# Graph layer kernel: adjacency with neighbouring column blocks interleaved, and one order of work for all engines

### Which function is being tuned?

```python
# layer 0
d_inv_sqrt = (jnp.sum(adj, axis=-1) + 1e-05) ** (-0.5)
adj_norm = d_inv_sqrt[..., :, None] * adj * d_inv_sqrt[..., None, :]
support = jnp.einsum('bni,io->bno', x, weight)
x = _layernorm(x + jnp.einsum('bnm,bmo->bno', adj_norm, support) + bias, axis=-1)
# layer 1
agg = epsilon * x + jnp.einsum('bnm,bmd->bnd', adj, x)
h = jnp.einsum('bnd,dh->bnh', agg, W1) + b1
h = jax.nn.silu(_rmsnorm(h, rms_weight))
out = jnp.einsum('bnh,hd->bnd', h, W2) + b2
x = _layernorm(x + out, axis=-1)
```

### What was edited?

The adjacency is laid out by the host so that two neighbouring column blocks are interleaved element by element: the tile in SBUF is (8 pairs, 128, 2) where it was (16, 128). Every reader of it now steps through it by two elements, and the degree reduction runs over pairs and sides. All 16 tiles use the one reduction; the adding by halves is gone. The features of the first product come in five loads where there were eight, and the five loads of constants are one. The list of direct float32 products has 42 entries where it had 60, over other (k, t); 12 of the 16 support tiles are scaled to a float32 copy where 6 were. The units of layer 0 are cut in 45 pieces where they were 31. The calls of all engines stand in a new order through both layers, layer 1 included; the helpers that ran over several blocks are cut into one call a block. Shown are the layouts, the degree path and parts of TensorE's list; the other engines' lists are changed likewise.

```diff
-DEG_STEPS = ((0,), (1,), (2,), (3,), (4,), (5,), (6, 7), (8, 9), (10, 11), (12, 13), (14, 15))
-
-
-HALVED = {0: 3, 1: 3, 2: 3, 3: 3}
-
-SCALED = (0, 1, 2, 3, 4, 5)
-
-POOL_S_LO = (0, 1, 2, 3, 4, 5)
+DEG_STEPS = ((0,), (1,), (2,), (3,), (4,), (5,), (6, 7), (8, 9), (10,), (11, 12), (13,), (14,), (15,))
+
+LOADS = (("xt", 0, 1), ("xt", 1, 1), ("xt", 2, 2), ("xt", 4, 2), ("xt", 6, 2), ("at", 0), ("at", 1), ("at", 2))
+
+SCALED = (0, 1, 2, 3, 4, 5, 6, 7, 8, 9, 10, 11)
+
+POOL_S_LO = (0, 1, 2, 3, 4, 5, 6, 8, 10)
 
 DIRECT = [
-    (0, 0), (1, 0), (2, 0), (0, 1), (1, 1), (3, 0), (2, 1), (3, 1), (0, 2), (1, 2), (2, 2), (3, 2),
-    (4, 0), (4, 1), (5, 0), (5, 1), (4, 2), (5, 2), (0, 3), (1, 3), (2, 3), (3, 3), (4, 3), (5, 3),
-    (6, 0), (6, 1), (0, 4), (1, 4), (2, 4), (3, 4), (4, 4), (5, 4), (7, 0), (7, 1), (6, 2), (7, 2),
-    (6, 3), (0, 5), (1, 5), (2, 5), (3, 5), (4, 5), (5, 5), (7, 3), (6, 4), (7, 4), (6, 5), (7, 5),
-    (8, 0), (9, 0), (8, 1), (9, 1), (8, 2), (9, 2), (8, 3), (9, 3), (8, 4), (9, 4), (8, 5), (9, 5),
+    (2, 0), (2, 1), (3, 0), (3, 1), (0, 2), (1, 2), (2, 2), (3, 2), (4, 0), (4, 1), (4, 2), (0, 3),
+    (1, 3), (2, 3), (3, 3), (5, 0), (5, 1), (4, 4), (5, 2), (4, 3), (6, 0), (6, 1), (4, 5), (6, 2),
+    (7, 2), (8, 4), (8, 5), (5, 3), (6, 3), (3, 6), (3, 7), (2, 6), (2, 7), (9, 4), (9, 5), (7, 3),
+    (8, 6), (8, 7), (9, 8), (9, 9), (8, 10), (8, 11),
...
+
+WHOLE = ((), (), (0, 1, 2), ())
+
+OUT_BANK = ((0, 1, 6, 7), (0, 1, 6, 7), (0, 1, 6, 7), (4, 5, 2, 3))
 
 
 WIDE = (0, 1)
...
-        at = sb("at", [P, NT, NT, P])
+        at = sb("at", [P, NT, UPC, P, 2])
...
-            return at[:, tiles[0]:tiles[-1] + 1, 2 * u:2 * u + 2, :].rearrange("p q t n -> p t q n")
+            return at[:, tiles[0]:tiles[-1] + 1, u, :, :].rearrange("p q n t -> p t q n")
...
-                sp.dma_start(at[:, k, :, :], adj_t[k]).then_inc(tile_in[k], 16)
-            sp.dma_start(bias_sb[:, :], bias0.to_broadcast([P, D])).then_inc(consts_in, 16)
-            sp.dma_start(eps_sb[:, :], eps.to_broadcast([P, 1])).then_inc(consts_in, 16)
-            sp.dma_start(b1_sb[:, :], b1).then_inc(consts_in, 16)
-            sp.dma_start(rms_sb[:, :], rms_w).then_inc(consts_in, 16)
-            sp.dma_start(b2_sb[:, :], b2.to_broadcast([P, D])).then_inc(consts_in, 16)
+                sp.dma_start(at[:, k, :, :, :], adj_t[k]).then_inc(tile_in[k], 16)
+            sp.dma_start(vectors_sb[:, :], vectors).then_inc(vectors_in, 16)
...
-                if k not in HALVED:
-                    dve.tensor_reduce(deg_part[:, k, :], at[:, k, :, :].rearrange("p t n -> p n t"), axis=AX.X,
-                                      op=ALU.add).then_inc(deg_parted, 1)
-                    return
-                n = list(HALVED).index(k)
-                if n >= 2:
-                    dve.wait_ge(deg_folded, step_of(list(HALVED)[n - 2]) + 1)
-                part = halves[:, n % 2, :, :]
-                count = sum(HALVED[i] - 1 for i in HALVED if i < k)
-                dve.tensor_tensor(part[:, 0:8, :], at[:, k, 0:8, :], at[:, k, 8:16, :], ALU.add).then_inc(halved, 1)
-                for level in range(1, HALVED[k]):
-                    width = 8 >> level
-                    dve.wait_ge(halved, count + level)
-                    last = dve.tensor_tensor(part[:, 0:width, :], part[:, 0:width, :], part[:, width:2 * width, :], ALU.add)
-                    last.then_inc(halved if level < HALVED[k] - 1 else deg_parted, 1)
+                dve.tensor_reduce(deg_part[:, k, :], at[:, k, :, :, :].rearrange("p u n t -> p n u t"), axis=AX.XY,
+                                  op=ALU.add).then_inc(deg_parted, 1)
...
-                    parts = parts_of(k)
-                    for i in range(parts):
-                        part = halves[:, list(HALVED).index(k) % 2, i, :] if k in HALVED else deg_part[:, k, :]
-                        last = pe.matmul(bank[DEG_BANK][:, k:k + 1], part, ones[:, 0:1], start=(i == 0),
-                                         stop=(i == parts - 1), skip_group_check=True)
+                    last = pe.matmul(bank[DEG_BANK][:, k:k + 1], deg_part[:, k, :], ones[:, 0:1], start=True, stop=True,
+                                     skip_group_check=True)
...
-                pe.matmul(bank[TILE_BANK[k]][:, half * D:(half + 1) * D], at[:, k, t, :], x1[:, t, :], start=fresh,
+                pe.matmul(bank[TILE_BANK[k]][:, half * D:(half + 1) * D], at[:, k, t // 2, :, t % 2], x1[:, t, :], start=fresh,
...
             times_w0(5)
+            fold_degrees(0)
             times_w0(6)
             times_w0(7)
-            fold_degrees(0)
             fold_degrees(1)
-            direct(0, 0)
-            direct(1, 0)
+            high(0, 2, 0)
+            low(0, 2, 0)
             direct(2, 0)
+            direct(2, 1)
             fold_degrees(2)
-            direct(0, 1)
-            direct(1, 1)
+            high(0, 2, 1)
+            low(0, 2, 1, free=True)
             direct(3, 0)
-            direct(2, 1)
             direct(3, 1)
             direct(0, 2)
             direct(1, 2)
             direct(2, 2)
+            fold_degrees(3)
             direct(3, 2)
             direct(4, 0)
             direct(4, 1)
-            fold_degrees(3)
+            direct(4, 2)
+            direct(0, 3)
+            direct(1, 3)
+            fold_degrees(4)
+            direct(2, 3)
+            direct(3, 3)
             direct(5, 0)
             direct(5, 1)
-            direct(4, 2)
+            direct(4, 4)
...
-            for c in (0, 1):
-                for u in range(UPC):
-                    aggregate2(c, u)
-            pe.wait_ge(w1_lo, 1)
-            pe.wait_ge(summed, NT)
-            times_w1(0)
-            for u in range(UPC):
-                aggregate2(2, u)
-                if u == 1:
-                    sum_squares(0)
-                if u == 2:
-                    spread_rms(0)
-            times_w1(1)
-            chunk_times_w2(0)
-            for u in range(UPC):
-                aggregate2(3, u)
-            times_w1(2)
-            chunk_times_w2(1)
-            times_w1(3)
-            chunk_times_w2(2)
-
-            pe.wait_ge(h_ready, NJ * HK)
-            pe.wait_ge(mean_ready, NJ)
-            for h in range(HK // 2):
-                for i in range(TPC):
-                    if (h, i) == (0, TPC - 1):
-                        pe.wait_ge(z_ready, NJ * HK)
-                    times_w2(3, i, [h])
-            for i in range(TPC):
-                times_w2(3, i, range(HK // 2, HK))
+            high2(0, 0)
+            low2(0, 0)
+            high2(0, 1)
+            low2(0, 1)
...
+            times_w2(2, 0, range(0, 7))
+            times_w2(2, 1, [0])
+            times_w2(2, 0, [7])
+            times_w2(2, 1, range(1, 3))
+            sum_squares(3)
+            times_w2(2, 1, range(3, 8))
+            times_w2(2, 2, [0])
+            spread_rms(3)
+            times_w2(2, 2, range(1, 8))
+            times_w2(2, 3, range(0, 8))
+            times_w2(3, 0, [0])
...
-            "adj_t": lay(adj[c].reshape(NT, P, NT, P).transpose(0, 3, 2, 1)),
+            "adj_t": lay(adj[c].reshape(NT, P, NT // 2, 2, P).transpose(0, 4, 2, 1, 3)),
```

More of the change, by code:

```diff
@@ L421, in activate, with split_w1 @@
[L421 to L430, removed]
+            def split_w1():
+                act.wait_ge(w1_in, 16)
+                act.copy(w1s[:, 0, :, :], w1_raw[:, 1, :, :]).then_inc(w1_hi, 1)
@@ L558, in _ @@
-            activate(2, *range(HK))
-            hidden(3, *range(HK))
-            for h in range(0, HK, 2):
-                activate(3, h, h + 1)
+            hidden(0, 0)
+            hidden(0, 1)
+            square(0, 0)
+            hidden(0, 2)
+            square(0, 1)
+            hidden(0, 3)
+            split_agg(1)
+            hidden(0, 4)
+            square(0, 4)
+            hidden(0, 5)
+            square(0, 5)
+            hidden(0, 6)
+            square(0, 6)
+            hidden(0, 7)
@@ new lines, in _ @@
+            square(0, 7)
+            split_hi("b", 2, 2)
+            split_hi("b", 2, 3)
+            split_hi("b", 2, 4)
+            split_hi("b", 2, 5)
+            split_hi("b", 2, 6)
+            for h in range(3):
+                activate(0, h)
+            split_hi("b", 2, 7)
+            split_s_hi(0, 0)
+            activate(0, 3)
+            split_s_hi(0, 1)
+            activate(0, 4)
+            split_s_hi(0, 2)
+            activate(0, 5)
+            split_s_hi(0, 3)
+            activate(0, 6)
@@ new lines, in _ @@
+            split_s_hi(0, 4)
+            activate(0, 7)
+            for h in range(5, 8):
+                split_s_hi(0, h)
+            split_agg(2)
+            hidden(1, 0)
+            square(1, 0)
+            hidden(1, 1)
+            square(1, 1)
+            hidden(1, 2)
+            split_hi("b", 3, 0)
+            hidden(1, 3)
+            split_hi("b", 3, 1)
+            hidden(1, 4)
+            square(1, 4)
+            hidden(1, 5)
+            square(1, 5)
```

(362 more changed lines are left out.)

941 lines of the change are left out of this document (491 added, 450 removed), and 23 rows, old and new, of tables (FIRST_UNITS, POOL_UNITS).

### What did one profiled run look like?

One profiled execution on the slowest core, in us unless ns is written; L12 is line 12 of the kernel. 1 busy time (PEld: TensorE's weight loads), 2 busy tenths in 40 slices (PEclk: granted clock), 3 DMA queues, 4 the chain that ended last, 5 costly groups with the idle time before them and its releaser, 6 DMA issues.

```text
span 319.1 us, 4354 instructions; the slowest of 8 cores (318.3 to 319.1 us)
## 1 busy us (share of the span) xinstructions
PE 304.6 (95%) x1620; PEld 264.0 (83%) x1620; DVE 225.1 (71%) x335; ACT 162.1 (51%) x246; POOL 163.5 (51%) x149
## 2 busy tenths in 40 slices
PE   4979999989999999999999989999999999999994
PEld 3868888988998888888888868888887888889993
DVE  0077999999997999994772448960259850892895
ACT  1243432444443375464725947985049492693740
POOL 1025571688979083312599993049105156069354
PEclk9998999999999999999999999999999999999998
DMA  7999999780000000026000000000000400000102
GB/s 172 335 344 337 334 346 345 218 272 0 3 1 0 2 0 2 0 77 189 0 0 0 2 0 0 2 1 0 2 0 0 164 35 0 0 3 0 68 33 99
DMA packets 7683, 27.01 MB, mean 85 GB/s; under 512 B 1136, under 2 KB 2928, under 8 KB 5360
## 3 DMA queue, kind: packets, MB, share of 16 engines
q1 hardware_dynamic: 7664, 26.75, 26.0%
HBM read 24.65 MB, written 2.10 MB: 84 GB/s over the span
## 4 chain that ended last, share of the span: by engine, by line
PE 54%; DVE 18%; POOL 13%; DMA 7%; ACT 4%; SPq 2%; issue 1%; POOLq 0%
DVE deg_part L737 13%; PE bank L1216 10%; PE bank L1182 8%; DMA at<-adj_t 7%; PE bank L1222 6%; POOL x L629 5%; PE bank L1193 5%; POOL sq L616 5%; PE bank L1284 4%; PE bank L1286 3%; PE bank L1280 3%; PE bank L1237 3%; PE bank L1235 3%; PE bank L1236 3%; PE bank L1270 2%; POOL ring_lo L274 2%
## 5 line engine op out<-in xcount | busy, mean ns | idle before, releaser
L359 ACT CAST ring_hi<-at 128x1024 fp32r<-128x1024 f32 (+2 forms) x52 | 50.3, 968 | 60.0 <-PE bank L1222 32.2
L274 POOL TENSOR_TENSOR ring_lo<-at,ring_hi 128x1024 fp32r<-128x1024 f32 (+2 forms) x20 | 43.6, 2184 | 53.1 <-ACT ring_hi L359 53.1
L274 DVE TENSOR_TENSOR ring_lo<-at,ring_hi 128x1024 fp32r<-128x1024 f32 (+2 forms) x32 | 42.4, 1329 | 20.5 <-ACT ring_hi L359 20.3
L1216 PE MATMUL bank<-ring_hi,feat 128*128 128x512 f32 x224 | 55.6, 390 | 0.0
L616 POOL TENSOR_TENSOR sq<-sq 128x512 f32<-128x512 f32 x28 | 38.4, 1373 | 31.9 <-ACT sq L419 26.5
L1216 PEld LDWEIGHTS bank<-ring_hi,feat 128*128 128x128 f32 x224 | 41.8, 188 | 8.7
L737 DVE TENSOR_REDUCE deg_part<-at 128x128 f32<-128x2048 f32 x12 | 44.9, 3793 | 1.6 <-DMA at<-adj_t 1.6
L1286 PE MATMUL bank<-w2s,s_lo 128*128 128x256 f32 x112 | 31.4, 281 | 0.0
L426 ACT ACTIVATE hid<-hid,rms_sb 128x512 f32<-128x512 f32 x32 | 21.2, 714 | 19.5 <-DVE hid L852 19.5
L1222 PE MATMUL bank<-ring_lo,feat 128*128 128x512 f32 x112 | 30.1, 390 | 0.2 <-DVE ring_lo L274 0.2
L1164 PE MATMUL bank<-x,at 128*128 128x256 f32 x120 | 28.7, 397 | 1.2 <-ACT x L377 1.2
(11 more groups left out here) (92 smaller groups left out, 570.1 us busy)
## 6 DMA issues: line engine op xcount, KB each, us to landing
at<-adj_t SPq DMA_DIRECT2D x16, 1024.0 KB, 28.9
xt_raw<-xt SPq DMA_DIRECT2D x8, 256.0 KB, 6.6
x<-x SPq DMA_DIRECT2D x4, 512.0 KB, 16.8
w_raw<-w SPq DMA_DIRECT2D x2, 1024.0 KB, 9.6
y<-x SPq DMA_DIRECT2D x6, 256.0 KB, 2.4
w_whole<-w SPq DMA_DIRECT2D x1, 1024.0 KB, 6.2
y<-x SPq DMA_DIRECT2D x4, 128.0 KB, 1.8
w_raw<-w SPq DMA_DIRECT2D x1, 256.0 KB, 2.7
```

The lines of the kernel that those rows point to most:

```text
L274: eng.tensor_tensor(ring_out(unit_lo, unit), unit_source(unit), ring_out(unit_hi, unit).bitcast(F32), ALU.subtract).then_inc(done, 1)
L359: act.copy(ring_out(unit_hi, unit), unit_source(unit)).then_inc(hi_ready, 1)
L1216: pe.matmul(agg_banks(c)[ob][:, :], feat[:, t, s, ob * P:(ob + 1) * P], hi[:, tt, :], start=(t == 0 and s == 0), stop=False)
```

### How long did it take before?

| what | value |
| --- | --- |
| time, two runs | 322.14 and 338.8 us |
| time of the profiled execution | 321.19 us |
| span of the profiled execution, slowest core | 319.1 us |
| TensorE busy | 304.6 us (95%) |
| VectorE busy | 225.1 us (71%) |
| ScalarE busy | 162.1 us (51%) |
| GpSimd busy | 163.5 us (51%) |
| DMA, share in the first seven fortieths of the span | 0.7 to 0.9 |

### What was predicted before the run?

TensorE was taken to bound the kernel, busy 304.6 of 319.1 us. Savings of 1.3 + 1.1 + 2.5 + 1 + 1, about 7 us, from 321.7 us gave 314.8 us, range 309 to 320.

### Did it help?

New time over old: 0.9815, so faster.

The changed kernel takes 0.9815 of the time before, 95% interval 0.9777 to 0.9854. Its times are 314.69 to 317.66 us (median 315.7), those of before 321.21 to 322.56 us (median 321.9). In some executions some cores ran at a lower clock; these executions and cores are left out of all numbers here.

The account below looks back on a forecast made before the run.

Parts of the forecast that it names:

- TensorE's work: Layer 0: 18 direct products turned into split ones save 1.3 us; folding without halves in the first four tiles saves 1.1 us.
- the waits of layer 0: TensorE waits 1.6 us for partial degrees, 1.2 for the first scaled support, 0.6 for the degree row; 2.5 us saved.
- 1 us of clock: After layer 0's pause the clock was 0.81 for 8 us, losing 1.5 us; 1 us counted as regained without the pause.
- waits on squares: Layer 1: waits for summed squares are 1.5 us; a finer order should give 1 us back.
- The way to slower: Step-of-two reads raise 84 direct-product instructions from 0.24 to 0.40 us, adding 13 us, about 328 us; slower had chance 0.09.

### Why was the prediction right, and where it was not?

The kernel became faster by 1.85%, about 6 us, to 315.7 us; 314.8 was forecast, with 309 to 320 as range. The interval, 1.5 to 2.2% faster, does not decide between faster by over 2%, which had a chance of 0.50, and within 2%, which had 0.41. The main cause: TensorE, which bounds the kernel, gets through layer 0 sooner. Its first product with W1 comes at 164.65 us on the median core, where it came at 169.45. The order of layer 1 adds 1.7 us: from that product to the end core 0 takes 147.6 us and not 149.3.

That gain of 4.8 us in layer 0 is not a sum of the change's parts. With the new layout alone the kernel gained 1.2 us up to that product and 0.33% of the time; with the first degrees folded early as well, 1.5 us. The new list of products and the rest of the change added the other 3.3 us on top of these two. The changed kernel with the old layout put back came 5.3 us later than the kernel before, as TensorE waited 6.7 to 8.3 us for degrees. With only the first degrees put back to their old place it came at 168.55 us and lost 3.9 us. So each part needs the others: with the new layout VectorE's reductions wait for tiles and not tiles for them, the early fold takes away a pause of 3 us ahead of TensorE's first adjacency product, and the new list has products to run then.

Point by point:

- TensorE's work was forecast to shrink by 1.3 us for 18 direct products turned into split ones and by 1.1 us for folding. Runs of one kind in the timeline give 1.4 and 0.9 us. Both sizes were about right.
- Of the waits of layer 0, 3.4 us on the slowest core, 2.5 were to go, and 1 us of clock. That core saved 1.7 us of waits and, as an estimate from clocks of 0.97 and 0.81 in two stretches of 8 us that rose to 1.00, 1.8 us of clock: the sum was near, the split was not. Over all cores the waits fell by 1.2 to 3.5 us. The three cores that had shown a low clock before saved 1.2 to 2.0 us of waits and 1.8 of clock; the others had waited longer instead and saved 2.3 to 3.5. (The new wait for a split, below, is not counted here.)
- The step that failed is where these savings were to come from. The forecast gave the new list of layer 0 1.3 us, for its 18 direct products less, and put 4.6 us on folding, on waits taken away by a shorter reduction and an early fold, and on the clock. In the old list, the new layout and the early fold together gave 1.5 us; the new list, with the rest of the change, gave the other 3.3. The runs showed why: with the layout alone the wait for partial degrees went, but three cores then waited as long for scaled supports and tiles (up to 2.4 us for supports), and four of the other five ran at a clock of about 0.8 for 8 us, where one of them had before. That the total came out within 1 us is luck in part: the list made up for what the other two did not give.
- Layer 1 was put at 1 us for waits on squares; it gave 1.7. Waits of 2.1 us (for squares, their inverse root and a low part) went, and 0.8 us for the hidden features came. The new order with the old layout gave 2.1 us, so the interleaved layout costs about 0.4 us there.
- Not foreseen: 12 support tiles are now scaled in the buffer of x, where 6 were, so the third load of x waits for the last direct products. GpSimd stood up to 2.5 us at that load, and TensorE up to 1.6 us behind GpSimd. It hits some cores only: the median core ended 6.5 us earlier (318.75 to 312.25) but the slowest, which sets the time, 4.1 us (319.1 to 315.0). With the last two loads of x exchanged, or with one split moved ahead of the bias, TensorE's wait was gone and the slowest core ended at 313.4 and 313.5 us. The times of these two kernels, 315.1 to 315.3 us, lie nearer to the forecast.
- The way to slower was that readers stepping by two elements pay for it, the direct products' weight loads above all. These take 196 ns (191 in the changed kernel with the old layout), and an instruction of a direct product 20.4/84 = 0.24 us as before. VectorE's splits of 1024 elements took 1385 ns (1374 with the old layout); ScalarE's casts rose from 1050 to 1133 ns, off the bottleneck.

The runs don't tell the part of the new list in layer 0 that is due to fewer direct products from the part due to smaller units; only the timeline's 1.4 us is known of the first. The merged loads were not tried alone; TensorE's first wait, for features, is 4.2 to 5.0 us with them and was 4.3 to 4.9.

### What carries over to other kernels?

An order of work made for certain durations can lose with others: here the same order gained 1.85% with reductions of 2.28 us and fell behind the old order with 3.76 (the first product with W1 at 174.8 us against 169.45; 324.8 us, one time, against a median of 322.6). When a change has several parts, undo each alone in the new kernel as well as doing each alone in the old one: alone in the old kernel, the layout looked worthless. When a buffer is given a longer life, look at the load that is waiting for it and at what stands behind that load in an in-order queue, and read all cores, since the slowest one sets the time.

### What did the hardware show that I had not expected?

VectorE's reduction of 2048 float32 elements per partition took 3.79 us when consecutive reads were 512 bytes apart and 2.28 us when they came in adjacent pairs. Reading every second element cost VectorE's subtractions of 1024 elements 1 to 3% (1374 and 1385 ns in the changed kernel with the layout alone exchanged, 1440 and 1477 in the kernel before); ScalarE's casts took 8% longer (1050 and 1133 ns). The Trainium skill, "SBUF — State Buffer", in the section "Door 1: The DMA port swizzle", says that SBUF has lines of 16 bytes and that two hits per line are needed for full bandwidth; VectorE's times agree with it, as both a pair and every second float32 make two hits in such a line and blocks 512 bytes apart make one.

A pause of TensorE was followed by a low clock more reliably than I had thought. With the first degrees late in the changed kernel, TensorE stood idle for 3.8 us and more, in two waits, ahead of its first adjacency product, and the granted clock from 24 to 32 us was 0.57 to 0.79 of full speed on all eight cores; a mean of 0.57 means that most of that stretch ran at the lower of the clock's two levels, 1.2 GHz and not 2.4. The changed kernel kept 1.00 there on all of them. It is not certain for shorter waits: in the kernel before, with 0.6 and 1.2 to 1.3 us of waiting ahead of that product, cores 0, 2 and 6 fell to 0.81 to 0.84, and core 5, with 0.6 and 1.5 us, kept 1.00.
